# A transformer layer on one core: the last block's last four heads stay on the chip, and VectorE scales the rows of blocks 12 to 14

**Profile.** How to read it: one execution, slowest core, us unless ns; L and a number is a source line. 1 busy time by engine, 2 the same in 40 slices (tenths; PEclk the granted TensorE clock), 3 DMA queues, 4 the chain that set the end, 5 groups by cost and what they waited for, 6 DMA issues and landing times. The chain is left out here.

```text
span 1870.0 us, 72704 instructions
## 1 busy us (share of the span) xinstructions
PE 1774.4 (95%) x30484; PEld 851.4 (46%) x30484; DVE 1592.5 (85%) x3980; ACT 1346.9 (72%) x2885; POOL 711.1 (38%) x1367
## 2 busy tenths in 40 slices
PE   7899999999999999999999999999999999999961
PEld 3345555454444445464444444455444444444421
DVE  5598888899899898988998898989899999999632
ACT  3447787878767677877777776877787877787850
POOL 4412221214244644422433535441334444331585
PEclk9989999999999999999999999999999999999975
DMA  8542414234241533424241443423324232310130
GB/s 228 157 133 69 131 43 113 76 91 114 87 114 51 143 97 91 129 74 113 83 110 61 116 126 79 126 69 97 103 73 111 63 102 65 103 40 27 52 98 23
DMA packets 141079, 176.74 MB, mean 95 GB/s; under 512 B 20240, under 2 KB 103696, under 8 KB 140752
## 3 DMA queue, kind: packets, MB, share of 16 engines
q1 hardware_dynamic: 139656, 171.39, 32.7%
q10 hardware_dynamic: 1096, 0.69, 0.1%
HBM read 103.61 MB, written 68.42 MB: 92 GB/s over the span
## 5 line engine op out<-in xcount | busy, mean ns | idle before, releaser
L1022 ACT ACTIVATE probs<-banks 128x512 f32<-128x512 f32 (+3 forms) x2560 | 1191.6, 543 | 406.4 <-PE banks L862 398.3
L1096 DVE TENSOR_REDUCE max_part<-banks 128x1 f32<-128x512 f32 (+3 forms) x1664 | 1050.8, 667 | 95.8 <-PE banks L862 88.3
L862 PE MATMUL banks<-k_stack,q_stack 96*32 96x512 bf16 (+3 forms) x10240 | 863.2, 350 | 13.1 <-DVE max_part L1096 7.1
L862 PE MATMUL banks<-q_stack,k_stack 99*32 99x512 bf16 (+3 forms) x10240 | 847.0, 349 | 12.6 <-ACT probs L1022 7.5
L973 PE MATMUL banks<-probs,v_group 128*32 128x512 f32 (+3 forms) x5120 | 588.7, 530 | 5.6 <-POOL probs L744 3.6
L744 POOL TENSOR_SCALAR_AFFINE_SELECT probs<-probs 128x512 f32<-128x512 f32 x256 | 163.5, 639 | 802.9 <-ACT probs L1022 779.3
L1099 DVE CUSTOM_DVE_ANT_0 masked_tile<-banks,causal 128x128 f32<-128x128 f32 (+3 forms) x896 | 422.4, 482 | 54.4 <-PE banks L862 50.8
L862 PEld LDWEIGHTS banks<-k_stack,q_stack 96*32 96x32 bf16 x10240 | 297.8, 96 | 371.2 <-issue 174.4
L862 PEld LDWEIGHTS banks<-q_stack,k_stack 99*32 99x32 bf16 x10240 | 293.9, 96 | 369.7 <-ACT probs L1022 199.6
L973 PEld LDWEIGHTS banks<-probs,v_group 128*32 128x32 f32 x5120 | 157.3, 110 | 76.1 <-issue 12.8
L862 PE MATMUL banks<-xT,wT 128*32 128x512 f32 x1024 | 133.2, 609 | 3.6 <-ACT xT L1034 3.0
(11 more groups left out here) (95 smaller groups left out, 877.4 us busy)
## 6 DMA issues: line engine op xcount, KB each, us to landing
v_scratch<-v_pad SPq DMA_DIRECT2D x32, 512.0 KB, 4.8
v_group<-v_scratch SPq DMA_DIRECT2D x64, 256.0 KB, 8.2
y_scratch<-o_sb SPq DMA_DIRECT2D x64, 256.0 KB, 4.3
q_parts<-parts SPq DMA_DIRECT2D x64, 192.0 KB, 3.1
k_parts<-parts SPq DMA_DIRECT2D x64, 192.0 KB, 3.2
q_stack<-q_parts SPq DMA_DIRECT2D x64, 192.0 KB
k_stack<-k_parts SPq DMA_DIRECT2D x64, 192.0 KB
x_in<-in_L_attn_x SPq DMA_DIRECT2D x18, 512.0 KB, 4.8
```

Source lines behind the costliest of these rows:

```text
L862: last = nc.tensor.matmul(out[lo:hi], left[:, lo:hi], right, **flags)
L1022: nc.scalar.activation(probs[:, s % PSLOTS, h, 0:w], st_ps[t % PS_RING][:, 0:w], ACT.Exp, scale=SCALE).then_inc(exps_done, 1)
L1096: last = nc.vector.reduce_max(slot, ps if kc < c else ps[:, 0:keys], AX_X)
```

**Timings so far.**

| | before |
|---|---|
| median of three runs | 1872.91 us |
| the profiled execution | 1871.84 us |
| its span | 1870.0 us |
| PE / DVE / ACT / POOL busy | 95% / 85% / 72% / 38% |
| last product of attention (probs times v_group) ends | 1806.75 us into the span |
| last product by Wo (block 15), 64 matmuls | starts at 1831.06 us, takes 6.27 us |
| granted TensorE clock, 1780 to 1807 us, then 1807 to 1831 us | 0.91, then 0.50 of full speed |

**Task.**

```python
q, k, v = heads(x @ Wq.T + bq), heads(x @ Wk.T + bk), heads(x @ Wv.T + bv)
att = einsum('bhqd,bhkd->bhqk', q, k) / sqrt(256)
att = softmax(where(tril(ones((T, T))), att, -inf))
y = einsum('bhqk,bhkd->bhqd', att, v).transpose(0, 2, 1, 3).reshape(B, T, C)
x = layernorm(x + y @ Wo.T + bo)
x_scale = maximum(max(abs(x), axis=-1), 1e-6) / 127
x_q = clip(round(x / x_scale), -128, 127)
x = layernorm(x + (x_q @ weight_q.T) * x_scale * weight_scale + bias)
```

**Patch.**

- Block 15 (`LAST_BLOCK`) gets a plan of its own, `plan_last`, and buffers of its own (set 2, over `v_pad`, the first `v_group` and `rest`, and some new small tiles). During the last group its first 12 heads are loaded, divided, projected and added to the residual.
- Behind the last step the output of the last four heads is not stored: ScalarE evicts it in two halves of 256 tokens, a product with a 0/1 matrix (`spread`) copies each head's denominator row over its 32 partitions, VectorE takes the reciprocal and multiplies, and TensorE projects by four heads' rows of Wo, laid out in `wo_last`.
- From there the block runs in halves of two tiles, with the layer norm's small operations on VectorE (the power stays on GpSimd), the normalising split between ScalarE and VectorE, and two stores.
- In blocks 12 to 14 the multiplication of the rows by their inverse scale is VectorE's (`DVE_SCALES`).
- Blocks 12 to 14 keep their places in the plan; what is left of their order is the planner's.

```diff
-BANKED = {"xT": 1, "qk": 2, "v": 2, "sc": 1, "rows": 1, "z": 2, "rT": 1, "ffn": 1, "w": 1}
-SHORT = ("rT", "w")
+BANKED = {"xT": 1, "qk": 2, "v": 2, "sc": 1, "rows": 1, "z": 2, "rT": 1, "ffn": 1, "w": 1, "zl": 1, "rh": 1}
+SHORT = ("rT", "w", "rh", "zl")
...
-    return (0, m + 1) if m <= BLOCKS - NC else (m % 2, (m - (BLOCKS - NC)) // 2 + (0 if m % 2 else BLOCKS - NC) + 1)
+    return {BLOCKS - 3: (1, 1), BLOCKS - 2: (0, BLOCKS - 2), LAST_BLOCK: (2, 1)}.get(m, (0, m + 1))
...
+DVE_SCALES = (12, 13, 14)
...
-            on_act(a["scaled"] + 0.5 * t, C, ("scaled", m, t), [("inv", m), ("xn", m, t)], None, 2)
+            if m in DVE_SCALES:
+                on_dve(a["scaled"] + 0.1 * t, 230, ("scaled", m, t), [("inv", m), ("xn", m, t)])
+            else:
+                on_act(a["scaled"] + 0.5 * t, C, ("scaled", m, t), [("inv", m), ("xn", m, t)], None, 2)
...
-for m, start in zip(range(BLOCKS - NC, BLOCKS), (8, 16, 28, 42)):
+for m, start in zip(range(BLOCKS - NC, LAST_BLOCK), LAST_STARTS):
     plan_final(m, NSTEP * (GROUPS - 1) + start)
+on_sp(NSTEP + 20, 200, ("wo_last",), [("copy_w", 3)], 4)
+def plan_last():
+    m, ahead = LAST_BLOCK, NSTEP * (GROUPS - 1) + 6
+    stored = [("store_y", g, NC - 1) for g in range(GROUPS - G, GROUPS - 1)]
+    on_sp(ahead, 640, ("load_den", m), stored + [("recip", m - 1)])
+    on_sp(ahead + 0.1, 2560, ("load_y", m), stored + [("store_v", m, 1)], 3)
+    on_sp(ahead + 0.2, 2560, ("load_xb", m), [("pv", GROUPS - 2, NSTEP - 1)])
+    on_dve(ahead + 5, 300, ("recip", m), [("load_den", m), ("inv_out", m - 1)])
+    on_sp(ahead + 6, 640, ("inv_out", m), [("recip", m)])
+    on_sp(ahead + 7, 2560, ("inv_in", m), [("inv_out", m)], 3)
+    for w in range(2):
+        on_pool(ahead + 8 + 3 * w, 1190, ("xb", m, w), [("load_xb", m)])
+        on_pool(ahead + 14 + 3 * w, 1190, ("mult", m, w), [("load_y", m), ("inv_in", m)])
+    for w in range(2):
+        for t in range(2):
+            on_pe(ahead + 20 + w + 0.3 * t, 870, ("z", m, w, t), [("mult", m, 0), ("mult", m, 1)],
+                  ("z", m, w) if t == 0 else None)
+        on_dve(ahead + 21 + w, 620, ("add_z", m, w), [("z", m, w, 1), ("xb", m, w)], ("z", m, w))
+    for w in range(2):
+        on_act(END + 0.1 * w, C, ("evl", w), [("pv", GROUPS - 1, NSTEP - 1)])
+        on_pe(END + 0.1 * w, 430, ("dn", w), [("evl", w)])
+        on_dve(END + 0.1 * w, 700, ("dv", w), [("dn", w)])
+        on_pe(END + 0.4 + 0.1 * w, 870, ("zl", w), [("dv", w)], ("zl", w))
+        on_dve(END + 4 + 0.1 * w, 600, ("add_zl", w), [("zl", w), ("add_z", m, w)], ("zl", w))
+        for t in (2 * w, 2 * w + 1):
+            on_dve(END + 4 + 0.1 * w, 335, ("lbn", 0, t), [("add_zl", w)])
+            if t % 2:
+                on_act(END + 7 + t, C, ("lxn", 0, t), [("lmom", 0)], None, 2)
+                on_act(END + 11 + t, C, ("lscaled", t), [("lamax", w)], None, 2)
+            else:
+                on_dve(END + 7 + t, 300, ("lxn", 0, t), [("lmom", 0)])
+                on_dve(END + 11 + t, 300, ("lscaled", t), [("lamax", w)])
+        on_dve(END + 9 + 2 * w, 900, ("lamax", w), [("lxn", 0, 2 * w), ("lxn", 0, 2 * w + 1)])
+        on_pool(END + 12 + w, 1190, ("lxnb", w), [("lxn", 0, 2 * w), ("lxn", 0, 2 * w + 1)])
+        on_dve(END + 12 + 2 * w, 900, ("lcap", w), [("lscaled", 2 * w), ("lscaled", 2 * w + 1)])
+        on_pe(END + 13 + 2 * w, 230, ("rh", w), [("lcap", w)], ("rh", w))
+        on_act(END + 14 + 2 * w, CH, ("lcopy", w), [("rh", w)], ("rh", w))
+        on_pe(END + 15 + 2 * w, 450, ("ffn", m, w), [("lcopy", w)], ("ffn", m, w))
+        on_dve(END + 16 + 2 * w, 800, ("lffn", w), [("ffn", m, w)], ("ffn", m, w))
+        (on_dve if w else on_pool)(END + 18 + 2 * w, 600 if w else 1190, ("lz2", w), [("lffn", w), ("lxnb", w)])
+    for which, place in ((0, END + 6), (1, END + 36)):
+        on_dve(place, 700, ("lvar", which), [("lbn", which, t) for t in range(TPC)])
+        on_pool(place, 1000, ("lrate", which), [("lvar", which)])
+        on_dve(place, 700, ("lmom", which), [("lrate", which)])
+    for t in range(TPC):
+        on_dve(END + 30 + t, 335, ("lbn", 1, t), [("lz2", t // 2)])
+        if t % 2:
+            on_act(END + 40 + t, C, ("lxn", 1, t), [("lmom", 1)], None, 2)
+        else:
+            on_dve(END + 40 + t, 300, ("lxn", 1, t), [("lmom", 1)])
+    for w in range(2):
+        on_sp(END + 44 + w, 1280, ("lstore", w), [("lxn", 1, 2 * w), ("lxn", 1, 2 * w + 1)])
...
-        if s in LAST:
+        if s in LAST and NC * g + c < NC * GROUPS - 1:
...
+        yT = [yT0[:], xT[:, 0], v_lines[:, 0].rearrange("p (i q) -> p i q", q=CH)]
+        inv = [inv0[:], xT[:, 1], v_lines[:, 1].rearrange("p (i q) -> p i q", q=CH)]
+        xb = [xb0[:], x_in[:, 0], v_rows[:, 0].rearrange("p (t c) -> p t c", c=C)]
+        z = [z0[:], x_in[:, 1], v_rows[:, 1].rearrange("p (t c) -> p t c", c=C)]
         spare = parts[:].rearrange("p u s t -> p (u s t)")
-        r_sb = [r0[:], spare[:, 0:TPC * C].rearrange("p (t c) -> p t c", c=C)]
-        rT = [rT0[:], spare[:, TPC * C:2 * TPC * C].rearrange("p (i q) -> p i q", q=CH)]
+        r_sb = [r0[:], spare[:, 0:TPC * C].rearrange("p (t c) -> p t c", c=C),
+                rest[:, 0].bitcast(BF16).rearrange("p (t c) -> p t c", c=C)]
+        rT = [rT0[:], spare[:, TPC * C:2 * TPC * C].rearrange("p (i q) -> p i q", q=CH),
+              rest[:, 1].bitcast(BF16).rearrange("p (i q) -> p i q", q=CH)]
+        spread = sb("spread", [P, HG, VW], F32)
+        wo_last = sb("wo_last", [P, C], F32)
+        stats_last = sb("stats_last", [P, 2, TPC, BN_STATS], F32)
+        moment_last = sb("moment_last", [P, 2, 8, TPC], F32)
+        amax_last = sb("amax_last", [P, 3, TPC], F32)
...
+            def spread_dens(w):
+                pe.wait_ge(last_evicted, w + 1)
+                if w == 0:
+                    pe.wait_ge(spread_ready, 1)
+                    pe.nop(nofuse=True)
+                product(st_ps[w][:, 0:C], spread[:].rearrange("p h f -> p (h f)"), o_sb[:, 1, w * C:(w + 1) * C],
+                        start=True, stop=True).then_inc(last_spread, 1)
+            def add_last_group(w):
+                pe.wait_ge(last_divided, w + 1)
+                if w == 0:
+                    pe.wait_ge(wo_last_loaded, 16 * HG)
+                    pe.nop(nofuse=True)
+                if TURN["zl", w] > 1:
+                    pe.wait_ge(ring_taken[BANK["zl", w]], TURN["zl", w] - 1)
+                    pe.nop(nofuse=True)
+                for t in range(2):
+                    tile = slice((2 * w + t) * P, (2 * w + t + 1) * P)
+                    last = product(ring("zl", w)[:, t * C:(t + 1) * C], o_sb[:, 0, tile], wo_last[:],
+                                   start=True, stop=True)
+                last.then_inc(ring_filled, 1)
...
+            def evict_last(w):
+                act.wait_ge(pv_done, NSTEP * GROUPS)
+                if w == 0:
+                    act.nop(nofuse=True)
+                    act.wait_ge(y_stored[1], 16 * GROUPS)
+                nc.scalar.activation(o_sb[:, 1, w * C:(w + 1) * C], o_ps[:, w * C:(w + 1) * C], ACT.Copy
+                                     ).then_inc(last_evicted, 1)
+            def last_normalise(which, t):
+                act.wait_ge(last_affine[which], 1)
+                nc.scalar.activation(z[2][:, t, :], z[2][:, t, :], ACT.Identity, bias=moment_last[:, which, 7, t:t + 1],
+                                     scale=moment_last[:, which, 4, t:t + 1]).then_inc(last_normed["act"][which], 1)
...
+            def scaled(m, t):
+                s, turn = set_of(m)
+                dve.wait_ge(x_inv_ready, m + 1)
+                dve.wait_ge(normed, TPC * (m + 1))
+                nc.vector.tensor_scalar(inv_lines(s)[:, t, :], z[s][:, t, :], amax[:, m % 2, 2, t:t + 1], MAGIC,
+                                        ALU.mult, ALU.add).then_inc(late_scaled, 1)
             def cap(m):
                 s, turn = set_of(m)
                 lines = inv[s].rearrange("p i q -> p (i q)").rearrange("p (t c) -> p t c", c=C)
-                dve.wait_ge(scaled_ready, TPC * (m + 1))
+                if m in DVE_SCALES:
+                    dve.wait_ge(late_scaled, TPC * (DVE_SCALES.index(m) + 1))
+                else:
+                    dve.wait_ge(scaled_ready, TPC * (m + 1))
                 nc.vector.tensor_scalar(r_sb[s], lines, MAGIC + Q_MAX, -MAGIC, ALU.min, ALU.add).then_inc(capped, 1)
                 dve.wait_ge(capped, m + 1)
                 nc.vector.tensor_scalar(r_sb[s], r_sb[s], -Q_MAX - 1.0, None, ALU.max).then_inc(rounded, 1)
-            work = dict(take=take_max, collect=collect_max, copy_rows=copy_max_rows, evict_qk=evict_qk, evict_v=evict_v, rest=rest_of,
...
+            def divide_last(w):
+                dve.wait_ge(last_spread, w + 1)
+                if w == 0:
+                    dve.wait_ge(y_stored[2], 16 * GROUPS)
+                    dve.nop(nofuse=True)
+                half = slice(w * C, (w + 1) * C)
```

(181 more changed lines are left out.)

85 lines of the change are left out of this document (67 added, 18 removed).

**Outcome.** Faster: a run takes 1.1% less time than it did.

The kernel takes 1851.19 us (median of four runs, 1849.22 to 1852.22), 21.7 us less than the 1872.88 us of before (median of four runs, the three above among them): a ratio of 0.9888, 95% interval 0.9876 to 0.9901. That is inside the predicted range and 1.2 us from the predicted 1850. The profiled execution took 1849.22 us with a span of 1847.5 us; between the two spans (1870.0 us before) the difference is 22.5 us.

A forecast was written before the change was run, and what follows sets the result against it. TensorE and ScalarE bind until attention's last product, then a chain of single operations. Block 15's 33 us plus 4 of collisions makes the tail 37 instead of 63; last product 3 later; net 23 gives 1850 us, range 1840 to 1860.

The forecast's parts named there:

- The main cause: Tail behind attention's last product: block 15 starts only after its output's trip through HBM; skipping it leaves 33 us alone.
- forecast of 9: Block 15 alone, behind the last product: up to its first statistics about 9 us.
- The two reciprocals: Block 15 before its first statistics: largest piece, an estimated 1.6 us each instead of the planned 0.7.
- The chain's saving: Block 15, statistics to store: about 21 us with halves instead of about 29, plus 3.4 for the store to land.
- about 29 us: Block 15 in the kernel before: time the old chain took from the statistics to the store.
- the collisions: Behind the last product: block 14's 27.5 us chain shares in-order engines with block 15, adding 4 us.
- the opening sentence: Whole kernel: TensorE and ScalarE bound it until attention's last product; behind it nothing overlaps and single operations set the end.
- The give-back: Before the last product: block 15's 5 us on GpSimd and 64 projection matmuls make that product 3 us later.
- relief of ScalarE: Scaled blocks: ScalarE loses 2.07 us per block, said to help.
- forecast of 37: Tail behind the last product: 37 us instead of 63, from 33 for block 15 alone plus 4 of collisions.

**Why the time landed where it was forecast, and which steps were off.**

**The main cause was right.** The prediction took the round trip of block 15 through HBM, with its projection and first residual behind it, as what sets the end. Before, block 15's first statistics were complete 32.1 us behind the last product of attention; after, with the last four heads kept on the chip, 9.3 us, for a forecast of 9. That shortens this stretch by 22.8 us, and the whole kernel became 21.7 us faster (1872.88 to 1851.19 us, ratio 0.9888, 0.9876 to 0.9901). Every kernel with the last four heads kept on the chip had the statistics at 9.3 or 9.4 us. With the rest of block 15 (what runs from its first statistics to the end, its chain) left undivided, its moments and normalising on GpSimd as before, and only the heads kept and VectorE scaling the rows of blocks 12 to 14, the kernel took 1857.63 us, 15.1 less than the 1872.69 of before beside it; the new form of the chain, in halves and with most small operations on VectorE, is worth the other 6.4 us. The two reciprocals, put at 1.6 us each where the planner has 0.7 for reciprocal and multiplication together, took 1.76 and 1.75 us.

**The chain's saving was underrated.** From the first statistics to the end I put 24.4 us (21 to the store and 3.4 for the store) for the new form alone, against 31.1 us for the old. With block 14's final part left out from behind its first statistics on, it took 21.4 us. The old chain's "about 29 us" to the store was misread as well: from 1838.87 to 1866.64 it is 27.8. Of the 9.7 us saved 3.0 are the moments of the two norms, 4.6 us each on GpSimd and 3.1 with all but the power on VectorE; how much the halves give without the split of the normalising between two engines was not tried.

**The term that failed is the collisions.** Block 14's chain was still running behind the last product, on the same engines, each of which takes its operations in the planned order, and I added 4 us for that; that is at odds with the opening sentence, by which nothing overlaps behind the last product. It costs 10.4: the halved chain took 31.8 us beside block 14 and 21.4 without it, and the whole kernel 1851.19 against 1840.01 us. The undivided chain at that place took 38.6 us beside block 14 and 31.1 when it was alone. So the new form is worth 6.8 us here, and sharing takes from it all that it won over the old chain alone (31.8 against 31.1 us). The 4 us was a guess with no rows behind it, although the rows of block 14's chain were there to be counted: it had 27.5 us of dependent work to go, and both chains go through VectorE and GpSimd all the way.

The trace shows the cost chiefly as order. The moments of the first norm took 7.9 us (1815.76 to 1823.64) beside block 14 and 3.1 us (1815.64 to 1818.70) without it. Most of that is one wait of 4.0 us: the power (the inverse root of the variance, the one small operation left on GpSimd) was planned on GpSimd behind three operations of block 14, the first of which itself waited for VectorE, so that for 1.2 of the 4.0 us GpSimd stood idle with the power ready. The quantisation behind them up to its first transposition took 8.5 against 4.6 us, with waits behind block 14 on ScalarE (1.2 us) and on VectorE (1.6 us). The remaining 1.7 us lie behind that.

A smaller part is slower operations. VectorE's four scalings of 128x256 took 3.03 us beside GpSimd's additions, 0.76 us each on average; two such operations with GpSimd idle took 0.60 us, 0.30 each. In the kernel before with VectorE scaling, four of them took 4.04 us beside GpSimd, where ScalarE had needed 2.07. The Trainium skill, page "SBUF — State Buffer", section "Who interferes with whom", calls the port pair that VectorE and GpSimd share "an exclusive lock"; these rows agree with waiting of that kind (3.03 us for four beside GpSimd, 0.60 for two without), though no run here takes the port apart from the rest.

**The give-back was put in the wrong place.** I had the last product 3 us later, because block 15's preparation goes onto a busy GpSimd and TensorE ahead of it. It came at 1806.43 instead of 1806.75 us. Three things are seen. First, between the same two evictions of attention output the preparation added 2.9 us with VectorE scaling (164.9 against 162.0) and 1.5 with ScalarE scaling (166.2 against 164.7), and the move of the scaling, whose relief of ScalarE I named and did not put into the sum, took off 2.7 without the preparation (162.0 against 164.7) and 1.3 with it: by one profile each, the two about cancel. Second, by the order in the traces, GpSimd's 5 us for block 15 were in part paid behind the last product: GpSimd was busy only 0.9 us more from 1780 to 1807 us, block 14's first normalising ended at 1813.91 instead of 1809.75 us, and block 14 stored 7 us later than before. How much of the 10.4 us of collisions comes from this delay was not tried. Third, a part of the projection fell into idle time: before, TensorE waited 2.05 us for the mask of the last product; after, the mask was done at 1804.18 and 1.18 us of the projection ran in that place.

Behind the last product the move of the scaling costs: with ScalarE scaling again the tail was 39.2 instead of 41.1 us. So the whole move is not to be seen in the time, 1852.22 against 1851.19 us with overlapping intervals (0.9882 to 0.9910 and 0.9876 to 0.9901), and alone in the kernel before it gives a ratio of 0.9991 (0.9980 to 1.0002).

**The sum.** Tail 41.1 us for a forecast of 37 (statistics 0.3 more, chain alone 3.0 less, collisions 6.4 more, and 0.4 lost in rounding), last product 0.3 us earlier for a forecast of 3 later: two errors of about 4 and 3 us in opposite directions. That 1850 was met within 1.2 us is luck; the cause and the 9 us to the first statistics were not.

**What to carry to other kernels.**

When a chain at the end of a kernel is taken off a long trip, look at which other chain is still running there: it moves into that chain's company, and what in-order engines make of two chains is paid in waits behind the other's operations, here 10 us with some slower operations among them. Count the neighbour's remaining operations on each shared engine before adding a lump for collisions, and look for a short step of the urgent chain that is ordered behind an operation that is not ready yet: here one such place cost 4 us. Work brought forward onto a full engine pushes other work back, so follow what it displaces. Work moved from one engine to another before the end can be right ahead of the last product and wrong behind it, so judge each stretch for itself.

**What the runs showed of the hardware that was not expected.**

- VectorE's reciprocal goes by the column: 0.18 us for 4, 0.54 for 64, 1.76 for 256 from PSUM, some 6.3 ns for each further column ((1.76 - 0.18) / 252), while the multiplication of the same 128x256 took 0.42 us. The Trainium skill, page "VectorE: DVE Perf Modes", section "First, the fixed hardware budget", says that the reciprocal is an iterative divide with a repeat count of 8. The trace agrees that it is several times dearer than a multiplication (1.76 against 0.42 us).
- In the last group of the kernel before, the granted clock was 0.91 on average from 1780 to 1807 us, TensorE being busy 22.18 of the 27 us; in the changed kernel, with block 15's projection in that stretch, it was busy 23.96 us and the clock 1.00, the full 2.4 GHz. What the clock alone gave back there was not measured.
- A dependent 128x4 operation takes the same time on both engines to within 0.04 us (0.20 on GpSimd, 0.16 on VectorE); the distance from one to the next was 0.28 to 0.30 us on GpSimd and 0.20 on VectorE, so a chain of them is a third shorter on VectorE when nothing stands between.
